# The last two W2 products in eight pieces between FFN1 steps

**Profiler page.** One profiled execution on the slowest core, in us unless ns is written; L12 is line 12 of the kernel. 1 busy time (PEld: TensorE's weight loads), 2 busy tenths in 40 slices (PEclk: granted clock), 3 DMA queues, 4 the chain that ended last, 5 costly groups with the idle time before them and its releaser, 6 DMA issues.

```text
span 1404.8 us, 29074 instructions; the slowest of 8 cores (1395.5 to 1404.8 us)
## 1 busy us (share of the span) xinstructions
PE 1326.5 (94%) x9183; PEld 804.7 (57%) x9183; DVE 1036.7 (74%) x1929; ACT 774.5 (55%) x1151; POOL 574.3 (41%) x609
## 2 busy tenths in 40 slices
PE   3899998999999868999999999999999999999998
PEld 1344444444444556666666666666666666666653
DVE  6566655767673577888888788887888888878874
ACT  2347665455556566555555555555555555555540
POOL 5353222576774005334333243333432443334335
PEclk8899999999999999999999999999999999999999
DMA  9979999338957200232133222321322224213223
GB/s 279 315 240 318 323 309 295 114 118 299 282 187 236 91 17 16 61 92 62 46 77 84 54 62 55 98 62 46 76 72 67 62 49 104 62 46 69 69 60 90
DMA packets 86133, 177.86 MB, mean 127 GB/s; under 512 B 40888, under 2 KB 41032, under 8 KB 85984
## 3 DMA queue, kind: packets, MB, share of 16 engines
q1 hardware_dynamic: 63376, 96.88, 21.9%
q10 hardware_dynamic: 17792, 61.77, 14.2%
q0 software_dynamic: 4816, 17.37, 7.7%
HBM read 124.28 MB, written 42.81 MB: 119 GB/s over the span
## 4 chain that ended last, share of the span: by engine, by line
PE 74%; DMA 8%; issue 6%; POOL 5%; DVE 4%; ACT 2%; ACTq 0%; DVEq 0%; POOLq 0%; SPq 0%
PE bk L652 30%; PE bk L670 15%; PE bk L672 8%; PE bT L672 7%; PE bk L575 4%; DMA q<-fw2t 3%; PE bk L577 3%; DMA q<-fw1t 3%; PE bk L635 2%; PE bk L636 2%; PE bC L617 1%; DMA q<-W 1%; POOL q L475 1%; POOL lnc L445 1%; ACT tapA L834 1%
## 5 line engine op out<-in xcount | busy, mean ns | idle before, releaser
L652 PE MATMUL bk<-nTw,q 128*128 128x258 bf16 x4096 | 495.3, 273 | 17.3 <-DVE y L1096 16.6
L834 ACT ACTIVATE tapA<-bk,cb_c,cw_c 128x256 f32<-128x256 f32 x512 | 288.3, 565 | 358.8 <-PE bk L652 310.1
L652 PEld LDWEIGHTS bk<-nTw,q 128*128 128x128 fp8e4 x4096 | 397.7, 98 | 118.6 <-issue 26.1
L670 PE MATMUL bk<-q,n2T 128*128 128x512 fp8e4 x1024 | 388.1, 379 | 1.7 <-DVE n2T L1146 1.6
L1089 DVE SCALAR_TENSOR_TENSOR tapA<-bk,cw_c,tapA 128x256 f32<-128x256 f32 x512 | 241.4, 480 | 156.1 <-ACT tapA L834 154.5
L536 POOL TENSOR_TENSOR qt<-h2a,s2b 128x1024 f32<-128x1024 f32 x64 | 158.3, 2478 | 336.9 <-DVE n2T L1146 178.3
L536 POOL TENSOR_TENSOR qt<-h2b,s2b 128x1024 f32<-128x1024 f32 x64 | 158.3, 2484 | 254.6 <-DVE n2T L1146 160.3
L1096 DVE SCALAR_TENSOR_TENSOR y<-bk,cw_c,tapA 128x256 f32<-128x256 f32 x512 | 222.1, 475 | 0.4
L575 PE MATMUL bk<-W1s,xnT 128*128 128x512 bf16 x512 | 198.3, 387 | 6.8 <-DVE W1s L986 5.1
L577 PE MATMUL bk<-W1s,xnT 128*128 128x512 bf16 x512 | 197.3, 385 | 0.0
L672 PE MATMUL bk<-q,n2T 128*128 128x512 fp8e4 x512 | 194.0, 379 | 0.0
(11 more groups left out here) (108 smaller groups left out, 1393.5 us busy)
## 6 DMA issues: line engine op xcount, KB each, us to landing
stg<-fw2t ACTq DMA_DIRECT2D x40, 512.0 KB, 10.4
xr<-xin SPq DMA_DIRECT2D x33, 512.0 KB, 12.5
scr_r<-rt SPq DMA_DIRECT2D x32, 512.0 KB, 5.1
ro<-scr_r SPq DMA_DIRECT2D x32, 512.0 KB, 3.6
ro<-xin POOLq DMA_DIRECT2D x32, 512.0 KB, 5.8
out<-ro SPq DMA_DIRECT2D x32, 512.0 KB, 2.7
q<-fw1t ACTq DMA_DIRECT2D x31, 512.0 KB, 11.5
q<-fw2t ACTq DMA_DIRECT2D x24, 512.0 KB, 15.1
```

The lines of the kernel that those rows point to most:

```text
L652: i = e.matmul(bank[:, 0:258], q1[:, kc * HID + hc * 128:kc * HID + (hc + 1) * 128], nTw[:, o:o + 258], start=(kc == 0), stop=(kc == KC - 1))
L670: e.matmul(b0[:, 0:512], lhs, q2[:, hc * D:hc * D + 512], start=(hc == 0), stop=(hc == HC - 1))
L834: e.activation(tapA[:, (k % 4) * WIN:(k % 4 + 1) * WIN], bank[:, 1:1 + WIN], Act.Identity, bias=cbc[:, hc:hc + 1], scale=cwc[:, hc * 3 + 1 ...
```

**Starting point.**

- time, median of 3 runs: 1408.2 us (1407.46 to 1409.69)
- profiled execution, its own time: 1406.35 us
- its span on the slowest core: 1404.8 us (cores 1395.5 to 1404.8)
- PE (TensorE matmul) busy: 1326.5 us, 94%
- DVE (VectorE) busy: 1036.7 us, 74%
- ACT (ScalarE) busy: 774.5 us, 55%
- POOL (GpSimd) busy: 574.3 us, 41%
- 482.2 to 516.4 us: PE, DVE, ACT busy: 23.04, 26.23, 23.62 of 34.2 us

**Computes.**

```python
xn = layernorm(x)                      # x: 4 x 8192 x 1024, float32
# attn branch
h = xn @ W1 + b1;  a, g = split(h, 2)  # 1024 -> 2 x 1024
y = depthwise_conv(a * sigmoid(g), softmax(csw), 15 taps)
attn = y @ W2 + b2                     # 1024 -> 1024: "the W2 product"
# ffn branch, activations rounded to int8 levels, weights to -1, 0, 1
h = bit_linear(xn, w1)                 # 1024 -> 4096: FFN1
h = silu(depthwise_conv(h, conv_w, 3 taps) + conv_b)
ffn = bit_linear(h, w2)                # 4096 -> 1024: FFN2
out = x + attn + ffn
```

**Change tried.** The W2 products of tiles 30 and 31 no longer run whole around FFN1 steps 4 and 5. Each is cut into four pieces of four matmuls, and one piece stands behind each pair of FFN1 steps from 4 and 5 to 18 and 19: tile 30 behind the pairs that begin with 4, 6, 8 and 10, tile 31 behind 12, 14, 16 and 18. VectorE's additions for the two tiles move from step 4 to step 13 and from step 6 to step 21 of its loop. The wait of tile 31's product for tile 30's addition (`v_r`) stays, now in the first piece of tile 31, behind FFN1 step 13.

```diff
-    def pe_w2(e, t):
+    def pe_w2(e, t, js=range(KC)):
         G = t // 2
-        e.wait_ge(a_cT, 4 * G + 4)
-        if t:
-            e.wait_ge(v_r, 2 * t)
-        else:
-            e.wait_ge(v_gl[1], 3)
-        for j in range(KC):
+        if js[0] == 0:
+            e.wait_ge(a_cT, 4 * G + 4)
+            if t:
+                e.wait_ge(v_r, 2 * t)
+            else:
+                e.wait_ge(v_gl[1], 3)
+        for j in js:
...
-        i.then_inc(t_o, 1)
+        if js[-1] == KC - 1:
+            i.then_inc(t_o, 1)
...
         for u in range(4):
             pe_conv(e, 33, u)
             pe_f1(e, u)
-        pe_w2(e, 30)
         pe_f1(e, 4)
         pe_f1(e, 5)
-        pe_w2(e, 31)
         for k in range(STEPS + HC + LAG):
...
                 if 6 <= k < STEPS:
                     pe_f1(e, k)
                     pe_f1(e, k + 1)
+                if 4 <= k < 20:
+                    j = k - 4
+                    pe_w2(e, 30 + j // 8, range(j % 8, j % 8 + 2))
...
                 dve_tap_right(e, k - 1)
                 dve_tap_right(e, k)
-            if k == 4:
+            if k == 13:
                 dve_r(e, 30)
-            if k == 6:
+            if k == 21:
                 dve_r(e, 31)
```

**After the run.** New time over old: 1.0023, so close to no change.

The changed kernel took 1409.88 us (median of 13 runs) where the kernel before took 1406.98 us in the 13 runs beside it. The ratio is 1.0023, with a 95% interval of 1.0015 to 1.0031: slower by 2 to 4 us, about 3.2 us.

The account below looks back on a forecast made before the run. TensorE was taken as the limit until the second W2 product ends, then the loop through SiLU, middle tap and VectorE's taps. -4.8 + 3.7 + 1.3 = +0.2 us: no change, 1408.4 us, range 1406.0 to 1411.0.

Parts of the forecast that it names:

- The gain: FFN1 step 4 starts at 467.04 instead of behind product 30; the second SiLU then starts some 4.8 us earlier.
- the loop through ScalarE and VectorE: Behind the W2 products this loop takes over as the limit, so the other 2 us of their 6.8 us stay.
- fit the idle time of each FFN1 pair: A piece costs 0.85 us of TensorE, about the idle time before FFN1 pairs, 1.06 and 0.78 us.
- The slower case that was named: Pieces behind steps 14 to 18 keep each FFN1 pair late: another 3 us lost, 1411.5 us; chance of slower 0.12.
- The loss at step 13: The piece there waits for tile 30's addition; next SiLU about 9.3 us behind the last instead of 5.68, 3.7 us lost.
- wait until 4.2 us behind the SiLU: At step 13, taps end 2.9 us after the SiLU; with two additions of 0.68 us the wait ends at 4.2.
- the piece at 5.0, and steps 14 to 16 follow late: Behind step 13's wait, tile 31's first piece ends 5.0 us after the SiLU and the next FFN1 steps run late.
- Tile 31's addition at step 21: It stands in the same VectorE chain as tile 30's addition and costs 1.3 us more.

**Why the prediction was right in its mechanism and too small in one term.**

The forecast was no change, 1408.4 us with a range of 1406.0 to 1411.0 us. The kernel took 1409.88 us, inside the range, but that is in part luck. The range was set around 1408.2 us for the kernel before, which took 1406.98 us in the runs beside the changed one. As a difference the forecast was +0.2 us, from -2.2 to +2.8; measured are +3.2 us (ratio 1.0023, 1.0015 to 1.0031, or 2.1 to 4.4 us), a little above that. A time more than 0.2% above the kernel before had been given a chance of 12%; the measured ratio lies just above this line, and its interval on both sides of it.

The main cause of the measured outcome is the place of tile 30's addition in VectorE's order. Tile 31's product uses the PSUM banks of tile 30's, so its first piece, now behind FFN1 step 13, must wait for VectorE's addition, which stands behind the taps of the same step. TensorE idles 4.9 us, its granted clock falls from 1.00 to 0.50, and the distance from the SiLU that closes FFN1 steps 8 to 11 (the third) to that of steps 12 to 15 (the fourth) grows from 5.67 to 11.51 us. That is 5.84 us, more than the 4.51 us that the change gains: 1.20 us for the addition in VectorE's order, 2.50 us for TensorE's wait, and 2.14 us for the half clock behind it. With only the additions moved, from step 13 to 11 and from 21 to 23, the same pieces make the kernel faster than before (ratio 0.9985, 0.9975 to 0.9994).

Point by point:

- The gain, from FFN1 step 4 starting at once instead of behind tile 30's product, was estimated at 4.8 us of the 6.8 us that the two products take on TensorE. It measured 4.51 us (within 0.03 us on every core). That the loop through ScalarE and VectorE keeps about 2 us was right.
- The pieces were said to fit the idle time of each FFN1 pair. They do: with the pieces in place and both additions at the end of a group of four steps, from the second to the eighth the SiLUs follow each other every 5.67 us, the pace without pieces, but for the one interval in which TensorE waits for tile 30's addition. The slower case that was named, pieces that keep each pair late, did not come: the two SiLU intervals behind the wait take 12.69 instead of 11.51 us, which is what tile 31's addition costs.
- The loss at step 13 was put at 3.7 us. It measured 5.84 us. That tile 31's first piece would wait until 4.2 us behind the SiLU was right (4.22 us on the slowest core). What follows the wait is the term that was too small: it was worked out from rows at full clock, as "the piece at 5.0, and steps 14 to 16 follow late", and took for granted that TensorE comes back from the wait as fast as it went in. With the wait filled with 20 useless matmuls the clock stayed at 1.00 and the loss was 3.70 us, the forecast figure; the other 2.14 us are the half clock, at which the FFN1 pair behind the wait took 3.56 us instead of 1.92. With tile 31's product in banks of its own there was no wait, and 1.20 us were left, those of the addition in VectorE's order.
- Tile 31's addition at step 21 was put at 1.3 us more. It measured 1.18 us; moved to step 23 it cost nothing.
- Not foreseen: 0.66 us between the ninth and the twelfth SiLU, where the first window gives way to the second and TensorE has waits of up to 2.3 us in both kernels. Its granted clock falls there as well: on one core of eight before, on all eight after, and on three to six cores of every other kernel. Each of these counts is from one execution, so how much of the 0.66 us belongs to the change, and why the changed kernel had it on all eight, is open.

The forecast sum was +0.2 us. With 2.14 us of half clock, 0.66 us further on, 0.3 us less gain and 0.1 us less loss at step 21, it comes to the 3.2 us measured.

**What to carry to other kernels.**

A wait of TensorE costs more than its length if the granted clock falls in it: the work behind it must be counted at the half clock, here 2.1 us on top of a loss of 3.7. When small pieces of work are spread into an engine's idle time, the place of the work that frees their buffer matters more than the pieces: put it where its engine idles anyway (here during SiLU, at the end of a group of four steps), and early enough for the first piece that needs the buffer. Two steps earlier took the wait from 4.9 to 1.9 us here, and not to nothing. For a stretch of 80 us in a kernel of 1400, events counted from a common start on every core show differences of 0.1 us, where the times of the whole needed 13 runs of each kernel to show 3.

**What the runs showed of the hardware.**

With tile 30's addition at step 11, a wait of TensorE of 1.9 to 2.0 us, with the same work before and behind it on every core, was followed by a granted clock near 0.5 on three cores of eight and by 1.00 on the other five, in each of three executions, with 1.68 us between the two outcomes. After the 4.9 us wait of the changed kernel all eight cores lost the clock. So the cost of such a short wait was not one number but two, and differed from core to core in one execution; what decides between them was not tried.

In the stretch where the second window starts, the changed kernel's slowest core showed this window (the stretch, its length, the busy time of PE, PEld, DVE, ACT and POOL, the granted TensorE clock, the DMA share and GB/s):

```profile
516.40:536.00 19.60, 13.63 (x102) 10.35 (x103) 15.37 (x35) 12.66 (x20) 2.45 (x2) 0.91 0.13 29
```

A clock of 0.91 over 19.6 us, where the slowest core before had 1.00 between the same times; in the kernel before, core 0 showed 0.91 there too. What starts it on one core and not on another was not tried.
